# Attention and mixture-of-experts layer: an earlier residual load, and PSUM banks dealt out anew between two score products

**Trace summary.** How to read it: one execution, slowest core, us unless ns; L and a number is a source line. 1 busy time by engine, 2 the same in 40 slices (tenths; PEclk the granted TensorE clock), 3 DMA queues, 4 the chain that set the end, 5 groups by cost and what they waited for, 6 DMA issues and landing times.

```text
span 1409.6 us, 24078 instructions
## 1 busy us (share of the span) xinstructions
PE 1117.0 (79%) x6434; PEld 718.7 (51%) x6435; DVE 771.8 (55%) x1507; ACT 664.5 (47%) x1233; POOL 573.5 (41%) x726
## 2 busy tenths in 40 slices
PE   3398858768777678588497873299999999999996
PEld 1133323333233243243243332288889888888986
DVE  2376646546566466366375613365555555555654
ACT  1078737547556466476385640133333333333332
POOL 4123213513414325224234333445555555555553
PEclk9689978978987888888796855599999999999999
DMA  7566843942933923924928639014364434222220
GB/s 184 68 100 178 127 116 128 122 135 91 137 120 104 154 93 123 150 76 120 138 99 252 262 121 298 16 32 112 83 158 98 99 67 124 36 36 41 39 37 7
DMA packets 69279, 157.98 MB, mean 112 GB/s; under 512 B 12309, under 2 KB 30621, under 8 KB 66869
## 3 DMA queue, kind: packets, MB, share of 16 engines
q1 hardware_dynamic: 34020, 73.90, 27.3%
q0 software_dynamic: 33888, 77.94, 20.2%
q10 hardware_dynamic: 1296, 5.24, 1.0%
HBM read 79.98 MB, written 52.61 MB: 94 GB/s over the span
## 4 chain that ended last, share of the span: by engine, by line
PE 56%; ACT 12%; DMA 11%; DVE 9%; issue 6%; DVEq 3%; SPq 1%; POOL 1%; POOLq 0%; ACTq 0%
PE psMax L661 14%; PE psT L638 12%; DMA xR<-x 8%; PE psT L483 6%; PE psO L494 6%; ACT probs L705 5%; PE psMax L649 4%; ACT Qs L745 3%; PE psM L515 3%; PE psM L545 2%; DVE negmax L852 2%; PE psM L529 2%; ACT wsplit L754 2%; PE psMax L469 1%; DMA cT<-ctxT 1%
## 5 line engine op out<-in xcount | busy, mean ns | idle before, releaser
L852 DVE TENSOR_REDUCE negmax<-psMax 128x2 f32<-128x1024 f32 x256 | 311.3, 1222 | 131.6 <-PE psMax L469 130.0
L705 ACT ACTIVATE probs<-psT 128x512 f32<-128x512 f32 x512 | 291.5, 599 | 94.1 <-PE psT L483 88.6
L483 PE MATMUL psT<-Qs,Ks 51*128 51x512 f32 x512 | 235.4, 524 | 45.5 <-ACT probs L705 33.3
L469 PE MATMUL psMax<-Ks,Qs 51*128 51x512 f32 x512 | 229.8, 527 | 20.7 <-DMA Qs<-zrows 16.9
L638 PE MATMUL psT<-Ws,XT 128*128 x852 | 229.9, 405 | 2.5 <-DVE XT L1132 1.3
L661 PE MATMUL psMax<-Ws,hT 128*128 x1704 | 218.2, 284 | 6.3 <-DVE hT L1144 6.3
L661 PEld LDWEIGHTS psMax<-Ws,hT 128*128 128x128 f32 x1704 | 205.3, 188 | 9.5 <-issue 9.5
L483 PEld LDWEIGHTS psT<-Qs,Ks 51*128 51x128 f32 x512 | 94.0, 210 | 188.9 <-ACT probs L705 138.1
L819 ACT CAST hT<-psMax 128x512 fp32r<-128x512 f32 x142 | 76.4, 590 | 226.6 <-PE psMax L649 226.6
L638 PEld LDWEIGHTS psT<-Ws,XT 128*128 128x128 f32 x852 | 151.4, 190 | 29.4 <-issue 3.1
L494 PE MATMUL psO<-probs,V 128*32 128x512 f32 x1024 | 157.6, 692 | 1.2 <-ACT probs L705 1.2
(11 more groups left out here) (162 smaller groups left out, 1452.4 us busy)
## 6 DMA issues: line engine op xcount, KB each, us to landing
wparts<-wsplit POOLq DMA_DIRECT2D x32, 1024.0 KB, 5.3
raw<-W POOLq DMA_DIRECT2D x32, 512.0 KB, 6.2
Ws<-wparts SPq DMA_DIRECT2D x16, 1024.0 KB
Ws<-wparts SPq DMA_DIRECT2D x32, 512.0 KB
Qs<-Qhi SPq DMA_DIRECT2D x32, 256.0 KB
Ks<-Khi SPq DMA_DIRECT2D x32, 256.0 KB
xA<-x SPq DMA_DIRECT2D x9, 512.0 KB, 4.5
cT<-ctxT SPq DMA_DIRECT2D x8, 512.0 KB
```

Source lines behind the costliest of these rows:

```text
L469: last = nc.tensor.matmul(psMax[:, 2 * (qt % 2) + par, :], Qs[rows, q, pair, qt * P:(qt + 1) * P].bitcast(F32R), Ks[rows, q, pair, :].bitc ...
L483: nc.tensor.matmul(psT[:, hh % 2, :], Ks[rows, q, 2 * g + hh // 2, kt * P:(kt + 1) * P].bitcast(F32R), Qs[rows, q, 2 * g + hh // 2, :].bit ...
L705: nc.scalar.activation(probs[:, j % 2, hh, :], psT[:, hh % 2, :], ACT.Exp, scale=SCALE).then_inc(exp_rd, 1)
L852: v.tensor_reduce(both[:, :, QT * (pair % 2) + qt], psMax[:, 2 * (qt % 2):2 * (qt % 2) + 2, :], AX, ALU.max, negate=True).then_inc(max_rd, 1)
```

**Starting point.**

| what | value |
|---|---|
| median of 3 runs | 1413.72 us (1410.27 to 1426.34) |
| profiled execution, its time | 1411.14 us |
| profiled execution, its span | 1409.6 us |
| mean granted clock of TensorE | 0.866 |
| TensorE matmul (PE) busy | 1117.0 us, 79% |
| VectorE (DVE) busy | 771.8 us, 55% |
| ScalarE (ACT) busy | 664.5 us, 47% |
| GpSimd (POOL) busy | 573.5 us, 41% |
| chain that ended last, by engine | PE 56%, ACT 12%, DMA 11%, DVE 9% |
| chain that ended last, the load of `xR` | 8% |

**Task.**

```python
# q: 8x512x256 after a layer norm, mem: the context, 8x512x256
q, k, v = heads(q @ Wq.T), heads(mem @ Wk.T), heads(mem @ Wv.T)   # 8x16x512x16
scores = einsum("bhqd,bhkd->bhqk", q, k) / sqrt(16)               # mask, all ones here
attn = softmax(scores, axis=-1)
x = x + einsum("bhqk,bhkd->bhqd", attn, v).merge_heads() @ Wo.T
# then: layer norm, gate of 8 experts, the best two, up to 2048 tokens for each expert
x = x + moe(layernorm(x), Wg, W1, b1, W2, b2)                     # 256 -> 1024, gelu -> 256
```

**Patch.** The load of the residual's input rows `xR` moves from the end of a batch's part of the SyncE queue to its front. Of the eight PSUM banks six are one tensor now. During attention the transposed product has four of them, one for each head of a step, where it had two; the maximum product has two, one slot of two heads, where it had four. The waits follow: a transposed tile waits for the exponential of the same head in the step before, and a maximum product for the reduction just before it. TensorE issues the four transposed products of a step in a row, then two maximum products, the value product and a job, then the other two maximum products and a job. In the expert phase the names `psMax` and `psT` stand for the same sizes as before.

```diff
@@ -217,8 +217,9 @@
         attention_end = place[0]
         assert max(weights_end, attention_end) <= nc.sbuf_usable_end - 64
 
-        psMax = ctx.enter_context(nc.psum_tensor("psMax", [P, 4, 512], F32))
-        psT = ctx.enter_context(nc.psum_tensor("psT", [P, 2, 512], F32))
+        six = ctx.enter_context(nc.psum_tensor("six", [P, 6, 512], F32))
+        psS, psE = six[:, 0:2, :], six[:, 2:6, :]
+        psMax, psT = six[:, 0:4, :], six[:, 4:6, :]
         psO = ctx.enter_context(nc.psum_tensor("psO", [P, 512], F32))
         psM = ctx.enter_context(nc.psum_tensor("psM", [P, 512], F32))
 
@@ -389,8 +390,13 @@
 
             def body(b, kind, q):
                 num = lambda name: number(b, kind, name)
+                if kind != FIRST:
+                    wait(sp, x1_done, 2 * (b - 1))
+                    sp.sem_inc(sp_step, 1)
+                    sp.dma_start(xR[:, :, :], ROWS4(b - 1)).then_inc(xr_in, 16)
                 if kind != LAST:
                     sp.wait_ge(job_rd, num("T1n") + 1)
+                    sp.sem_inc(sp_step, 1)
                     sp.dma_start(xA[:, :, :], ROWS4((b + 2) % NB)).then_inc(xa_in, 16)
                     if not isinstance(b, int) or b + 2 < NB:
 
@@ -416,10 +422,6 @@
                         sp.wait_ge(w_st[i], 16 * 2 * SLOTS)
                     sp.wait_ge(st_mm, 64 * b)
                     load_quarters((0, 1), (0, 1))
-                if kind != FIRST:
-                    wait(sp, x1_done, 2 * (b - 1))
-                    sp.sem_inc(sp_step, 1)
-                    sp.dma_start(xR[:, :, :], ROWS4(b - 1)).then_inc(xr_in, 16)
                 if kind == LAST:
                     sp.wait_ge(job_rd, num("N3p"))
                     load_quarters((2,), (0, 1))
@@ -464,9 +466,9 @@
                             pe.wait_ge(staged_q[i], QPARTS * (b + 1))
                             pe.wait_ge(staged_k[i], KPARTS * (b + 1))
                 if par == 1:
-                    wait(pe, max_rd, 4 * (NP * b + pair) + qt - 1)
+                    wait(pe, max_rd, 4 * (NP * b + pair) + qt)
                 rows = slice(64 * par, 64 * par + ROWS)
-                last = nc.tensor.matmul(psMax[:, 2 * (qt % 2) + par, :],
+                last = nc.tensor.matmul(psS[:, par, :],
                                         Qs[rows, q, pair, qt * P:(qt + 1) * P].bitcast(F32R),
                                         Ks[rows, q, pair, :].bitcast(F32R), start=True, stop=True)
                 if par == 0:
@@ -478,9 +480,9 @@
                 if kt == 0 and hh == 0:
 
                     pe.wait_ge(mput, 4 * (NG * b + g + 1))
-                wait(pe, exp_rd, G * (STEPS * b + j) + hh - 1)
+                wait(pe, exp_rd, G * (STEPS * b + j) + hh + 1 - G)
                 rows = slice(64 * (hh % 2), 64 * (hh % 2) + ROWS)
-                nc.tensor.matmul(psT[:, hh % 2, :],
+                nc.tensor.matmul(psE[:, hh, :],
                                  Ks[rows, q, 2 * g + hh // 2, kt * P:(kt + 1) * P].bitcast(F32R),
                                  Qs[rows, q, 2 * g + hh // 2, :].bitcast(F32R), start=True, stop=True).then_inc(st_mm, 1)
 
@@ -583,24 +585,20 @@
                     pb, pq = b + pair // NP, (q + pair // NP) % 2
                     amid, after = ([n for n in half if n in names] for half in JOBS[j])
 
-                    scores_t(b, kind, j, 0, q)
+                    for hh in range(G):
+                        scores_t(b, kind, j, hh, q)
                     if ahead:
-                        scores_max(pb, pair % NP, qt, 1, pq)
-                    scores_t(b, kind, j, 1, q)
-                    if ahead:
-                        scores_max(pb, pair % NP, qt, 0, pq)
+                        for par in (1, 0):
+                            scores_max(pb, pair % NP, qt, par, pq)
                     if j > 0:
                         values(b, j - 1, q)
                     elif kind != FIRST:
                         values(b - 1, STEPS - 1, 1 - q)
                     for name in amid:
                         job(b, kind, name, q)
-                    scores_t(b, kind, j, 2, q)
                     if ahead:
-                        scores_max(pb, pair % NP, qt + 1, 1, pq)
-                    scores_t(b, kind, j, 3, q)
-                    if ahead:
-                        scores_max(pb, pair % NP, qt + 1, 0, pq)
+                        for par in (1, 0):
+                            scores_max(pb, pair % NP, qt + 1, par, pq)
                     for name in after:
                         job(b, kind, name, q)
             batches(pe, body)
@@ -702,7 +700,7 @@
                 if hh == 0:
                     wait(act, pv_mm, n - 1)
                 act.wait_ge(st_mm, G * n + hh + 1)
-                nc.scalar.activation(probs[:, j % 2, hh, :], psT[:, hh % 2, :], ACT.Exp,
+                nc.scalar.activation(probs[:, j % 2, hh, :], psE[:, hh, :], ACT.Exp,
                                      scale=SCALE).then_inc(exp_rd, 1)
 
             def out_copy(b, g):
@@ -849,7 +847,7 @@
                 g = pair // 2
                 dve.wait_ge(smax_mm, 4 * (NP * b + pair) + qt + 1)
                 both = negmax[:, g % 2, :].rearrange("p (r c) -> p r c", r=2)
-                v.tensor_reduce(both[:, :, QT * (pair % 2) + qt], psMax[:, 2 * (qt % 2):2 * (qt % 2) + 2, :], AX, ALU.max,
+                v.tensor_reduce(both[:, :, QT * (pair % 2) + qt], psS[:, :, :], AX, ALU.max,
                                 negate=True).then_inc(max_rd, 1)
 
             def split_max(g, free):
```

**After the run.** Run time went down by 6.1%.

The changed kernel takes 1327.65 us (median of 4 runs, 1324.99 to 1333.63) against 1412.56 us before: a ratio of 0.9386, with a 95% interval of 0.9317 to 0.9454. It is about 85 us faster, where 120 us were forecast.

The account below looks back on a forecast made before the run. TensorE, busiest and in program order, was taken to set the end of the attention batches through its waits. 1413.7 - 106 - 12 - 22 + 19 = 1293 us, range 1262 to 1325 us.

Parts of the forecast that it names:

- a stall of 106 us: Attention batches: TensorE's standstill behind VectorE's residual addition, waiting for input rows, should vanish with the earlier load; about 106 us.
- 12 us of clock: Output projection behind the stall: TensorE comes out slow; ending this saves an estimated 2 us a batch, 12 us in six.
- 22 us from exponentials: Transposed product: with more room, two thirds of the 33.3 us TensorE lost to the exponentials should go, 22 us.
- 19 us for the single slot: Maximum product: 0.3 us lost where VectorE also does a residual or gate, some eight places in each of eight batches.
- near 2 us: Maximum product's one-slot cycle: the 1222 ns reduction, then a 524 ns product, with an estimate for signals.
- a half step of 2.6 us: Attention batch before the change: (102.67 - 18.71) / 32, about 2.6 us, so the one-slot cycle mostly fits.
- The rival to the early load as the cause: Load-alone run: batches lose the rest of the stall to something else, like staging copies; 1308 us, 1304 to 1313; no chance given.
- The way to end slower that was named: Single slot: 256 reductions each expose half a microsecond more on TensorE, 128 us, about 1424 us; slower by over 1%: 0.04.

Follow-up runs that it names:

- half the maximum: Row maximum taken over the first 256 of 512 keys: changed kernel so cut 1290.63 us; kernel with only the load moved, same cut, 1272.1 us.

**Why the direction was right and 35 us were missed.**

The forecast was 1293 us: a stall of 106 us that ends, 12 us of clock, 22 us from exponentials that no longer hold TensorE up, less 19 us for the single slot of the maximum product. The kernel took 1327.65 us. The main cause of the gain is the early load: with the load alone moved and the banks as before, the kernel took 1292.57 us, 120 us less than before. The main cause of the missing 35 us is the single slot, whose price was forecast too low (how far this is shown is said at the end of this part): TensorE's wait for the row maximum rose from 3.8 to 52.3 us, and the early load without the new banks is 35 us faster than both changes together. The other cause is the 12 us of clock: with the load alone TensorE's busy time fell by that much, and with the new banks and order beside it by 1.5 us only.

**The stall of 106 us was right.** VectorE's residual addition waited 108.5 us for its input rows in six batches, and TensorE stood still for 105.6 us behind it. In the changed kernel neither wait is left.

**The clock was right for the load, and lost again with the banks.** The forecast was that TensorE comes out of the stall slow, which costs 2 us a batch. Each of batches 1 to 5 took 102.2 us before and 81.9 us with the load alone, 20.3 us less, of which TensorE's standstill was 17.6 us (105.6 / 6). The other 2.7 us are TensorE's busy time: 75.7 us in the mean of these batches before and 72.9 us with the load alone. The output projection behind the stall, 3.57 us long before, takes 1.99 us. Busy time of one such batch, before, with the load alone, and in the changed kernel (stretch and its length, busy us and instructions of TensorE's products, its weight loads, VectorE, ScalarE and GpSimd; then granted clock, share of the DMA engines, GB/s):

```profile
352.20:454.80 102.60, 75.34 (x400) 34.72 (x396) 58.74 (x103) 59.60 (x110) 36.34 (x53) 0.82 0.55 120
```

```profile
316.00:398.00 82.00, 71.90 (x400) 32.64 (x396) 58.56 (x103) 59.34 (x110) 36.17 (x53) 0.92 0.67 151
```

```profile
336.70:423.10 86.40, 74.35 (x398) 35.22 (x396) 58.30 (x102) 59.24 (x110) 37.04 (x53) 0.90 0.64 143
```

With the load alone the same 400 products are busy 3.4 us less in this batch, at a mean granted clock of 0.92 instead of 0.82, a mean of stretches at 1.2 and at 2.4 GHz. The Trainium skill (TensorE: Matmul & The Clock Gate, Part 1) says that the default is the throttled clock and that activity releases it; this trace agrees, as the batch without the 18 us of standstill has the higher mean (0.92 against 0.82).

Over the whole span TensorE's products are busy for 1117.0 us before. With the load alone and in the changed kernel the profile has (busy us, share of the span and instructions of each engine):

```profile
PE 1104.8 (86%) x6434; PEld 709.7 (55%) x6435; DVE 771.5 (60%) x1507; ACT 664.1 (51%) x1233; POOL 572.4 (44%) x726
```

```profile
PE 1115.5 (84%) x6434; PEld 721.3 (54%) x6435; DVE 772.7 (58%) x1507; ACT 659.9 (50%) x1233; POOL 573.5 (43%) x726
```

The load alone saves 12.2 us of it, as forecast, and the changed kernel saves 1.5 us. The mean granted clock is 0.866 before, 0.902 with the load alone and 0.893 in the changed kernel. How much of the 10.7 us between the last two is clock, and how much comes from other pairs of products that overlap in the new order, no run separates.

**The start was left out.** Ahead of the first batch TensorE makes twelve maximum products one after the other, with nothing between them. Before (start us, us, engine, line, operation; idle time before it and what ended it):

```profile
59.96 0.80 PE L469 MATMUL psMax<-Ks,Qs 51*128 51x512 f32 x2 [0.34 <-DVE negmax L852]
61.09 0.80 PE L469 MATMUL psMax<-Ks,Qs 51*128 51x512 f32 x2 [0.33 <-DVE negmax L852]
```

After:

```profile
58.91 0.80 PE L471 MATMUL six<-Ks,Qs 51*128 51x512 f32 x2 [1.32 <-DVE negmax L850]
61.02 0.79 PE L471 MATMUL six<-Ks,Qs 51*128 51x512 f32 x2 [1.32 <-DVE negmax L850]
```

A product and its reduction took 1.13 us while two slots let them overlap, and take 2.11 us in turn (granted clock 0.50, that is 1.2 GHz, in this stretch of both kernels). The forecast had this cycle ("near 2 us") and used it only for the batches, where a half step of 2.6 us leaves room. The first batch's load comes 10.75 us later (88.63 against 77.88 us). With the second slot given back at the start alone it came 9.2 us earlier again, and the kernel took 1314.54 us, 13 us less than the changed kernel.

**The single slot in the batches was sized at half.** The forecast was 0.3 us lost at some eight places in each batch, 19 us. Of the 52.3 us of wait, 13.2 us lie at the start (ten products that wait 1.32 us), and 39.1 us in the batches. The average half step of 2.6 us does leave room for a cycle of 2 us; what it hides is that VectorE does not come to its reductions evenly. Two of the places can be seen in one batch, around the residual additions. TensorE, after:

```profile
360.33 1.99 PE L547 MATMUL psM<-wo_sb,oN 128*128 128x256 f32 x8 [0.30 <-DVE oq L881]
...
362.83 0.39 PE L471 MATMUL six<-Ks,Qs 51*128 51x512 f32 x2
...
366.07 0.49 PE L471 MATMUL six<-Ks,Qs 51*128 51x512 f32 x2 [1.26 <-DVE negmax L850]
366.49 1.99 PE L547 MATMUL psM<-wo_sb,oN 128*128 128x256 f32 x8
...
371.97 0.49 PE L471 MATMUL six<-Ks,Qs 51*128 51x512 f32 x2 [1.59 <-DVE negmax L850]
```

VectorE in the same stretch:

```profile
362.55 0.69 DVE L889 TENSOR_TENSOR x<-psM,xR 128x512 f32<-128x512 f32 x1 [0.53 <-PE psM L547]
...
364.66 0.18 DVE L840 BATCH_NORM_AGGREGATE mv<-bst 128x2 f32<-128x6 f32 x1
364.79 1.23 DVE L850 TENSOR_REDUCE negmax<-six 128x2 f32<-128x1024 f32 x1
366.61 1.23 DVE L850 TENSOR_REDUCE negmax<-six 128x2 f32<-128x1024 f32 x1 [0.59 <-PE six L471]
```

The scores lay ready from 363.2 us (362.83 + 0.39), but VectorE came to them at 364.79 us, after the residual and its statistics. TensorE stood still for 1.26 us until the slot was read, and then VectorE for 0.59 us until it was filled. With two slots and the load alone, VectorE does the two reductions in one go and TensorE does not wait:

```profile
338.58 1.99 PE L546 MATMUL psM<-wo_sb,oN 128*128 128x256 f32 x8 [0.30 <-DVE oq L884]
...
342.92 0.72 PE L470 MATMUL psMax<-Ks,Qs 51*128 51x512 f32 x2
...
343.75 1.99 PE L546 MATMUL psM<-wo_sb,oN 128*128 128x256 f32 x8
```

```profile
343.04 2.35 DVE L853 TENSOR_REDUCE negmax<-psMax 128x2 f32<-128x1024 f32 x2
```

From the first output projection to the second it is 5.17 us there (338.58 to 343.75) and 6.16 us in the changed kernel (360.33 to 366.49). So a second slot can be worth little by the mean rate and much for such bursts. That the reduction's length matters more with one slot is shown by halving it: the changed kernel then took 1290.63 us, 37 us less, and the kernel with the old banks and the early load 1272.1 us, 20.5 us less. The gap between the two layouts shrank by 16.5 us, to 18.5 us. That TensorE has to wait for the reader at all is a matter of the kernel's own semaphores; the Trainium skill (PSUM — Partial Sum Buffer, "PSUM bank collisions raise a hardware error") says that the chip neither arbitrates nor stalls when two engines access one bank in the same partitions at once, and that software guards it with semaphores, in the simple version by bank. No run here left the guard out.

Not all of these waits are lost time, because other waits shrink beside them. In batches 1 to 5 of the changed kernel TensorE waits 26.3 us for reductions, 5.3 us a batch, where the early load alone has no such wait, but a batch is only 3.1 us longer. In the same batches its wait for the exponentials is 9.4 instead of 17.4 us. Over the whole span a job's wait until VectorE has read `psM` (for `oq`) shrank too, before and after:

```profile
PE psM L529 <- DVE oq L883: 16.2, 7, 2.9
```

```profile
PE psM L531 <- DVE oq L881: 1.8, 3, 0.7
```

**The exponentials gave less than forecast.** The wait of the transposed products for them fell by 16.5 us (33.3 to 16.8 us), where 22 us were forecast. With the new banks and the order of before no such wait is in the trace, so with four banks it need not be there. That what is left comes from the four products in a row is likely but not shown, as TensorE waits 14.6 us longer for reductions in that kernel. Four in a row is still the better order with these banks: the other one took 1343.82 us.

**The sum.** In the profiled executions (1409.6 and 1327.3 us) the terms of the forecast can be set against what TensorE did, as its busy and its idle time add up to the span:

| term | forecast, us | measured, us |
|---|---|---|
| standstill behind the residual addition | -106 | -105.6 |
| clock: busy time of TensorE's products | -12 | -1.5 |
| wait for the exponentials | -22 | -16.5 |
| wait for the reduction in the single slot | +19 | +48.5 |
| all other idle time of TensorE | 0 | -7.2 |
| sum | -121 | -82.3 |

The last term is what is left, so the table closes by its making. The failed step is the price of the single slot: 48.5 us instead of 19. Of the 29.5 us between them 9.4 lie at the start (13.2 less the 3.8 of before), which was not looked at, and 20.1 in the batches, where a mean rate stood in for bursts. The clock's 12 us, of which 1.5 stayed, are the second term that failed. That the two bank terms nearly cancel (19 - 22 = -3 us) was thus wrong: by the runs the new banks and the new order cost 35 us.

The rival to the early load as the cause, that without the stall the batches lose most of its time to something else, would have left the load alone at 1304 us or more by its estimate; it took 1292.57 us. The way to end slower that was named, half a microsecond on each of 256 reductions, did not come: 48.5 / 256 is 0.19 us. Its 1424 us also left out the 22 us that the same forecast took from the exponentials; with them its sum is 1402 us.

Open is how the 35 us split. The start is shown by giving its slot back (13 us), and 16.5 us of the gap depend on the reduction's length, which takes in a part of the start. For the rest the single slot is the likely cause and not shown: with half the maximum 1.1 us a batch is left over the old banks, and which product waits there was not followed further.

**What to carry to other kernels.**

A buffer's second slot is not priced by comparing the mean period with the cycle of one slot: go through the consumer's program order and look for the places where it does something long before it reads, and for stretches, such as a prologue, where nothing lies between two fills. Do not read a wait that grew as time lost: set it beside the waits that shrank and beside the engine's busy time, and check that all of them add up to the span. When a change has two parts, price each against the trace by itself; here the earlier load alone is worth about 120 us and the new banks take 35 us back. The load gained that much here only by its place: it was queued behind staging copies, and is now issued as soon as its buffer is free.

**What was not expected of the hardware.**

In the changed kernel four transposed products in a row take 0.73 us. With the load alone two transposed and two maximum products in turn take as long (340.51 to 341.24 us):

```profile
362.26 0.73 PE L485 MATMUL six<-Qs,Ks 51*128 51x512 f32 x4
```

```profile
340.51 0.49 PE L484 MATMUL psT<-Qs,Ks 51*128 51x512 f32 x1
340.51 0.72 PE L470 MATMUL psMax<-Ks,Qs 51*128 51x512 f32 x2
340.85 0.39 PE L484 MATMUL psT<-Qs,Ks 51*128 51x512 f32 x1
```

In both orders neighbours lie on different halves of the rows, and the pairs run at the same time whichever tile they write; no run here puts neighbours on the same half. So a group's busy time can nearly halve (235.4 to 129.6 us) with the same products of about the same length, and only the engine's total tells whether work was saved.
